# Output projection three units back in place of two, two buffers for attention's parts, and q's norm split over two units

**Profile.** The page is one execution under the profiler, slowest core; times in us unless marked ns, Lnnn a source line. Parts: engine busy times, 40 slices in busy tenths (PEclk is TensorE's granted clock), DMA queues, the critical chain, the costliest instruction groups (busy, mean ns, idle before and its releaser), DMA issues.

```text
span 492.2 us, 8698 instructions
## 1 busy us (share of the span) xinstructions
PE 449.6 (91%) x2129; PEld 203.8 (41%) x2129; DVE 384.2 (78%) x842; ACT 281.9 (57%) x690; POOL 266.3 (54%) x326
## 2 busy tenths in 40 slices
PE   3799999998899999999999999999999999978894
PEld 1255555444344344444444344444444344433452
DVE  4976665467888888888788888887878888888786
ACT  1345453356667666766667666666676667665320
POOL 5733332136665666566666666566666665664300
PEclk9999999999899999999999999999999999999999
DMA  7961002003897987898988877888877887666502
GB/s 241 356 193 65 0 3 83 1 1 83 161 198 166 158 176 153 169 169 167 172 174 170 164 161 160 168 169 168 173 169 166 161 160 143 125 129 118 107 1 85
DMA packets 180518, 68.70 MB, mean 140 GB/s; under 512 B 167632, under 2 KB 167760, under 8 KB 180368
## 3 DMA queue, kind: packets, MB, share of 16 engines
q1 hardware_dynamic: 180496, 68.45, 65.6%
HBM read 26.22 MB, written 1.05 MB: 55 GB/s over the span
## 4 chain that ended last, share of the span: by engine, by line
PE 39%; issue 18%; DVE 16%; ACT 12%; POOL 11%; DMA 1%; POOLq 1%; DVEq 1%; ACTq 0%; SPq 0%
PE o_proj L461 13%; POOL rms L1152 9%; PE scores L325 7%; DVE ring L951 4%; PE o_proj L325 4%; PE pv L325 4%; PE scores L429 4%; DVE attnT L782 3%; ACT attnT L697 3%; ACT stage L679 3%; DVE w_parts L782 2%; DVE stage L957 2%; PE scores L529 2%; PE q_proj L325 2%; ACT ring L684 2%
## 5 line engine op out<-in xcount | busy, mean ns | idle before, releaser
L1192 POOL TENSOR_SCALAR stage<-ring,inv_total 128x512 f16<-128x512 f32 x128 | 96.6, 755 | 125.2 <-DVE inv_total L944 122.5
L684 ACT ACTIVATE ring<-ring,neg_max 128x512 f32<-128x512 f32 x128 | 92.0, 719 | 59.5 <-DVE neg_max L951 59.5
L957 DVE SCALAR_TENSOR_TENSOR stage<-ring,inv_wide,stage 128x512 f16<-128x512 f32 x128 | 108.5, 848 | 20.3 <-POOL stage L1192 19.8
L461 PE MATMUL o_proj<-w_parts,attnT 128*128 128x512 f16 x384 | 88.4, 380 | 19.6 <-DVE attnT L782 19.6
L429 PE MATMUL scores<-kT,qT 128*128 (+1 forms) x384 | 103.5, 381 | 2.1 <-DVE normed L802 2.1
L445 PE MATMUL pv<-ctx_mem,vals 128*128 128x512 f16 x384 | 94.1, 382 | 2.1 <-DMA ctx_mem<-stage 2.1
L951 DVE CUSTOM_DVE_ANT_0 ring<-scores,mask 128x512 f32<-128x512 f32 x128 | 86.7, 678 | 4.3 <-PE scores L429 4.0
L1137 POOL TENSOR_TENSOR w_parts<-stage,w_parts 128x512 f16<-128x512 f32 (+1 forms) x68 | 79.1, 1163 | 3.7 <-issue 1.0
L461 PEld LDWEIGHTS o_proj<-w_parts,attnT 128*128 128x128 f16 x384 | 35.0, 98 | 72.4 <-DVE attnT L782 27.7
L1152 POOL TENSOR_TENSOR rms<-ss_eps,neg_half 128x4 f32<-128x4 f32 x48 | 61.9, 1289 | 4.0
L690 ACT ACTIVATE inv_wide<-inv_total 128x1 f32<-128x1 f32 x128 | 25.8, 202 | 58.7 <-DVE inv_total L944 58.6
(11 more groups left out here) (98 smaller groups left out, 487.7 us busy)
## 6 DMA issues: line engine op xcount, KB each, us to landing
stage<-in_wq SPq DMA_DIRECT2D x36, 256.0 KB, 3.6
stage<-in_wo SPq DMA_DIRECT2D x32, 256.0 KB, 3.7
stage<-in_wk SPq DMA_DIRECT2D x8, 256.0 KB, 6.3
ctx_mem<-stage SPq DMA_TRANSPOSE x128, 3.3
stage<-in_wv SPq DMA_DIRECT2D x4, 256.0 KB, 5.2
ring<-in_wv SPq DMA_DIRECT2D x4, 256.0 KB, 7.3
acc<-in_x SPq DMA_DIRECT2D x1, 1024.0 KB, 10.0
stage<-in_ctx SPq DMA_DIRECT2D x1, 1024.0 KB, 4.9
```

The costliest lines, as they stand in the source:

```text
L461: last = nc.tensor.matmul(OP[:], attnT[:, a, h * P:(h + 1) * P], w_parts[:, o_slot[parity], s, h], start=(h == 0 and n == 0), stop=(h == R ...
L684: nc.scalar.activation(ring[:, h], ring[:, h], ACT.Exp, bias=neg_max[:, h:h + 1], scale=-1.0, accum_out=total[:, h:h + 1]).then_inc(exp_re ...
L957: nc.vector.scalar_tensor_tensor(probs[:, h, LO], ring[:, h], inv_wide[:, h:h + 1], probs[:, h, HI], ALU.mult, ALU.subtract).then_inc(p_lo, 1)
L1192: nc.gpsimd.tensor_scalar(probs[:, h, HI], ring[:, h], inv_total[:, h:h + 1], P_SCALE, ALU.mult, ALU.mult).then_inc(p_hi, 1)
```

**Timings so far.**

| what | value |
|---|---|
| time, median of 3 runs | 494.49 us (493.86 to 494.93) |
| profiled execution | 494.06 us, span 492.2 us |
| TensorE matmul busy | 449.6 us, 91% of the span |
| TensorE weight load busy (beside the matmuls) | 203.8 us, 41% |
| VectorE busy | 384.2 us, 78% |
| ScalarE busy | 281.9 us, 57% |
| GpSimd busy | 266.3 us, 54% |
| packets of the hardware DMA queue | 65.6% of 16 engines' span |

**Computes.**

```python
def attention(h, ctx):                       # h: (2, 256, 512), ctx: (2, 512, 512)
    q = (h @ wq.T)    # 32 heads of 128
    k = (ctx @ wk.T)  # 8 heads of 128, each used by 4 heads of q
    v = (ctx @ wv.T)
    q, k = rmsnorm(q, q_norm_w), rmsnorm(k, k_norm_w)     # over the 128 of a head
    scores = einsum('bhqd,bhkd->bhqk', q, k) / sqrt(128) + mask
    attn = softmax(scores)
    out = einsum('bhqk,bhkd->bhqd', attn, v)
    return out.reshape(B, Q, 32 * 128) @ wo.T

x = x + attention(layernorm(x), ctx)
y = layernorm(x)
dots = softmax(y @ centroids.T / 0.1)        # 64 clusters
hits = dots > 0.01
out = where(any(hits, 1)[:, None] & any(hits, 0)[assignments][None, :], y @ weight.T + bias, 0)
x = x + out
```

**Patch.** The output projection in unit `u` takes the attention of unit `u-3`, and so does its addition to `acc`; `attnT` gets a buffer for even and one for odd units, laid over the unused half of a weight stage. In the last group from its second unit on the projection is two units back again, and its second unit holds one projection more, in slot 0. GpSimd's `inv_rms` for q moves from slot 2 to slot 3, VectorE's `q_norm` from slot 3 to slot 0 of the next unit, `q_high` from slot 0 to 1, `q_low` from slot 1 to 2, and the DMA transpose of q from behind the probabilities of slot 0 to behind those of slot 1.

```diff
-        attnT = sb("attnT", [P, 2, N], F16)
+        attnT = stage[:, WK1, 2 * N:4 * N].bitcast(F16).rearrange("p (b s n) -> p b s n", b=2, s=2)
...
@@ SyncE
-                        if h == 0 and turns_q:
+                        if h == 1 and turns_q:
                             turn_q(u + 2, (tt + 2) % TT, tt % 2)
...
@@ TensorE
-                        last = nc.tensor.matmul(OP[:], attnT[:, a, h * P:(h + 1) * P], w_parts[:, o_slot[parity], s, h],
+                        last = nc.tensor.matmul(OP[:], attnT[:, tt % 2, a, h * P:(h + 1) * P], w_parts[:, o_slot[parity], s, h],
...
+                    prev3 = (g, tt - 3) if tt >= 3 else (g - 1, tt + 1)
...
-                        if h == 2 and past(u, 2):
+                        if last_group and (tt, h) == (1, 0):
+                            o_proj(u - 3, *prev3, (parity + 1) % 2)
+                        if h == 2 and last_group and tt >= 1:
                             o_proj(u - 2, *prev2, parity if tt >= 2 else (parity + 1) % 2)
+                        elif h == 2 and past(u, 3):
+                            o_proj(u - 3, *prev3, parity if tt >= 3 else (parity + 1) % 2)
...
@@ ScalarE
-            def attn_part(u):
+            def attn_part(u, side):
                 act.wait_ge(pv_done, u + 1)
-                if past(u, 1):
-                    act.wait_ge(o_proj_done, u)
-                nc.scalar.activation(attnT[:, HI], PV[:], ACT.Copy,
+                if past(u, 2):
+                    act.wait_ge(o_proj_done, u - 1)
+                nc.scalar.activation(attnT[:, side, HI], PV[:], ACT.Copy,
                                      scale=A_SCALE / (P_SCALE * V_SCALE)).then_inc(attn_hi, 1)
...
-                            attn_part(u - 2)
+                            attn_part(u - 2, tt % 2)
...
-                        if h == 0 and turns_q:
+                        if h == 1 and turns_q:
                             q_high(v - 1, g, tt, tt % 2)
...
@@ VectorE
-                low_part(attnT[:, LO], PV[:], A_SCALE / (P_SCALE * V_SCALE), attnT[:, HI]).then_inc(attn_lo, 1)
+                low_part(attnT[:, side, LO], PV[:], A_SCALE / (P_SCALE * V_SCALE), attnT[:, side, HI]).then_inc(attn_lo, 1)
...
-                        if h == 3 and past(u, 2):
+                        if last_group and (tt, h) == (1, 1):
+                            add_out(u - 3, (tt + 1) % TT)
+                        if h == 3 and last_group and tt >= 1:
                             add_out(u - 2, (tt + 2) % TT)
+                        elif h == 3 and past(u, 3):
+                            add_out(u - 3, (tt + 1) % TT)
...
-                        if h == 3 and has_v:
-                            q_norm(v, (tt + 1) % 2, Q_BANK[tt % 2])
-                        if h == 1 and turns_q:
+                        if h == 0 and turns_q:
+                            q_norm(v - 1, tt % 2, Q_BANK[(tt + 1) % 2])
+                        if h == 2 and turns_q:
                             q_low(v - 1, tt % 2)
...
@@ GpSimd
-                        if h == 2 and has_v:
+                        if h == 3 and has_v:
                             inv_rms((tt + 1) % 2, q_ss, q_eps, q_rms, v)
```

**Forecast.** The prediction took TensorE to bound the loop over units almost alone: 494.5 - 13.5 + 1.5 + 0.5 = 483.0 us, leaned to 482.5 for a loosened VectorE. Range 478.5 to 489 us in 8 cases of 10.

**Effect.** Change in run time: +0.37%.

The changed kernel takes 496.55 us (495.19 to 497.91, 11 runs) against 494.49 us of the kernel before in the same comparison (493.07 to 495.59, 11 runs). The ratio is 1.0037, with a 95% interval of 1.0022 to 1.0052: slower by 0.4%, where 482.5 us had been forecast. The profiled execution took 497.91 us, span 495.8 us; it is the longest of the 11, so the two traces differ by more (3.6 us of span) than the medians do (2.06 us).

What follows compares the result with a forecast made beforehand.

Steps and rivals of the forecast that it cites:

- TensorE bounds the kernel almost alone: Loop over units: TensorE busy 37.9 to 38.9 us of every 40, a unit 10.92 us, about 0.55 us idle.
- its rival: Loop: VectorE, GpSimd and DMA transposes pace units, the projection's wait moves whole to PV; 498 us, slower 0.07.
- The projection's wait goes, 13.5 us: Loop: TensorE's output projection stops waiting for attention's low part, 0.5 us in each of about 27 units.
- 1.5 us for such waits: Loop: some new short waits of PV for transposed probabilities should appear, adding 1.5 us.
- counter-case: Loop: wait moves whole to PV, q's later transpose queue adds 0.1 us a unit; 498 us, slower 0.07.
- With rms and norm moved, the norm's wait of 0.8 us goes: VectorE's norm of q no longer waits for GpSimd's power in the loop, 14 times 0.8 us in 150.
- One projection moves to the last group and costs 0.5 us: Last group: one projection comes from the third unit, TensorE has room, its addition may cost VectorE 0.5 us.

Runs made afterwards that it cites:

- lightened kernels: Changed kernel and kernel before, each with q's rms power replaced by a constant addition and weights' low parts made for 4 of 512 columns: 474.78 and 473.62 us.

**Why the prediction was wrong.**

The prediction said 482.5 us, faster; the kernel took 496.55 us against 494.49, ratio 1.0037. Two questions follow: why the gain stayed away, which the runs answer, and where the 2.06 us more come from, which they do not.

**The main cause.** The loop over units is not paced by TensorE. It is paced by a round of VectorE, ScalarE and GpSimd: mask and exponential, reciprocal, the high part of the probabilities on GpSimd (`p_high`), their low part on VectorE (`p_low`), and the next head. GpSimd also does the power of q's rms and the low parts of the weights between its `p_high`s. The round takes 11.03 us a unit before and 11.01 us after the change; TensorE's 48 matmuls need 10.36 us. Replacing only the power on GpSimd (1.37 us a unit) by an addition of constants (0.56 us) made the changed kernel 477.08 us, TensorE busy 240.0 of 240 us of the loop, where it was busy 229.5. The DMA engines did not hold the pace either: their busy share rose from 0.84 to 0.92 with the faster loop. With the power replaced and the low parts of the weights made for 4 of 512 columns, the kernel before takes 473.62 us with its projection still two units back, and TensorE waits for attention no more in the loop. So the wait that the change removes was left over by the round, and it went as soon as the round was short.

**"TensorE bounds the kernel almost alone."** This step failed. It was read from TensorE's 95% against VectorE's 82% in the loop. But VectorE's remainder was not free: its waits sum to 41.6 us in the 240 us of 160 to 400, all for ScalarE and GpSimd, none for scores. Engines that wait for one another inside a round can pace a kernel at 82% busy. The prediction did name this course as its rival ("paced by the round of VectorE, GpSimd and the DMA transposes") and gave slower 0.07. Rows of the kernel before spoke for it: VectorE's waits did not name TensorE once, while TensorE's only wait named VectorE. Its 10.92 us a unit, read from one distance of four units, are 11.03 over 24.

**"The projection's wait goes, 13.5 us."** The wait went, its time did not. In 160 to 400 us 11.1 us of waiting for the attention part became 10.4 us of waiting for transposes by PV, which is fed by the same round. The move of the projection alone left the loop at 11.03 us a unit. The prediction had 1.5 us for such waits. Its own counter-case named this course, the wait moving whole to PV; its 498 us came from a loss of 0.1 us a unit that did not happen.

**"With rms and norm moved, the norm's wait of 0.8 us goes."** Not so: it is 0.83 us. Both were moved by one slot, so their distance is what it was: a `p_low` and a reciprocal on VectorE against the addition of epsilon and the power on GpSimd. What the move bought VectorE elsewhere (the attention part, 9.1 us in 240, and 4.9 us at `p_low`) it lost at the sum of squares (1.0 to 15.4 us). That loss comes with the moves of q: with them alone the wait is 16.1 us in 160 to 415 us, without them 1.0. The likely reason, argued from the timelines only: `q_low`, the low part of q, which had stood ahead of that sum and covered ScalarE's work, now stands behind it.

**Even without that wait the gain would have stayed away.** With the norm put later, the wait is gone and the kernel takes 493.97 us, the loop 10.99 us a unit. `p_low` grew from 859 to 1027 ns on average, because GpSimd's order (power, `p_high`, weights' low part) was unchanged and `p_low` ends about 0.55 us behind that low part. Moving the rms one slot ahead of its norm did help, to 488.95 us and 10.83 us a unit. The rest returned as a wait of `p_low` for GpSimd (9.7 to 30.6 us in 255), and the power itself took 1.01 us in place of 1.37.

**"One projection moves to the last group and costs 0.5 us."** The runs do not fix this term. From VectorE's part of attention in unit 28 to the end the two traces show 66.7 us before and 68.5 us after the change, and 2.7 us more in the pair of lightened kernels, where the loops are equal. In the last group's second unit of the changed kernel the projections wait 3.6 us for additions to `acc`, and VectorE then waits 2.23 us at one place for scores, as this timeline shows.

```profile
439.69 4.28 PE L461 MATMUL o_proj<-w_parts,stage 128*128 128x512 f16 x12 [2.31 <-DVE acc L973]
...
444.92 0.69 DVE L956 CUSTOM_DVE_ANT_0 ring<-scores,mask 128x512 f32<-128x512 f32 x1 [2.23 <-PE scores L429]
```

But the kernel with q's rms put back in slot 2 has the additional projection too and takes 66.7 us there, and the kernel with q's moves alone has none and takes 67.9 us. TensorE's granted clock from 438 to 446 us is 0.79 in the two that take longer and 1.00 in the other two, but it is 1.00 in both lightened kernels from 404 to 440 us, so it is not all of the difference. With the additional projection in a bank of its own the kernel took 495.41 us, not clearly apart from the changed kernel.

**Where the 0.4% lie** is open. The loop does not hold them. The 2.28 us by which the changed kernel's trace is late at unit 4 are no fixed cost: the kernel with the additional projection in another bank is the same program up to there and reaches unit 4 at 160.78 us, as the kernel before does at 160.76. The changed kernel's trace has a granted clock of 0.94 to 0.95 for TensorE from 100 to 130 us, and the projection of q at 114.01 takes 3.98 us in it; in the other two the clock is 1.00 there and it takes 2.75 us. The projection alone (495.61 us) and q's moves alone (495.3 us) lie 1.0 and 0.7 us above the kernel before, each within its noise; the two together would be most of the 2.06 us, which is argued and not shown.

What also stays open: how much of the kernel before's loop hangs on the power alone. It was taken out together with the low parts there. The kernels with the power replaced also compute with other values of q, and that this leaves the time alone was not tried.

**What to carry to other kernels.**

Before an engine is called the bound, see whether the others wait for it: an engine for which nobody waits is likely a follower, here at 95% busy, and removing its wait then only moves the wait. A wait inside a round can be slack beside another engine's order of work, and two ends of a wait moved by the same slot keep it. Test a suspected round by making one engine's instruction cheap: here a 128x4 operation on GpSimd cut from 1.37 to 0.56 us a unit was worth 19 us of the kernel, and TensorE's projection moved back a unit was worth nothing.

**What the runs showed of the hardware.**

VectorE's `p_low` does not get done beside GpSimd's low part of the weights. `p_low` takes 0.74 us alone, and 1.22 and 1.40 us when the low part runs (less where they overlap less); where it was prolonged, it ended 0.53 to 0.56 us behind the low part's end (257.71 and 258.26 in the changed kernel, 261.82 and 262.36 with the norm later, 226.33 and 226.88 with the rms in slot 2). With the low part cut to 4 columns `p_low`'s mean is 745 ns in the changed kernel and 743 ns in the kernel before. These rows of the changed kernel show one such meeting.

```profile
256.55 1.16 POOL L1146 TENSOR_TENSOR w_parts<-stage,w_parts 128x512 f16<-128x512 f32 x1
...
257.04 1.22 DVE L962 SCALAR_TENSOR_TENSOR stage<-ring,inv_wide,stage 128x512 f16<-128x512 f32 x1
```

The Trainium skill, SBUF — State Buffer, section "SBUF: two separate sides", says that VectorE and GpSimd share a port pair which is an exclusive lock: a VectorE instruction with two SBUF inputs and a GpSimd instruction that reads SBUF exclude each other for the whole instruction. For the low part the trace agrees: `p_low` has two 128x512 inputs in SBUF, and its end is tied to the end of GpSimd's instruction. For the power it agrees only when `p_low` comes first: the power takes 1.37 us in the loop of the changed kernel, where `p_low` starts 0.2 us ahead of it, and 1.01 us with the rms in slot 2, where `p_low` starts 0.2 us behind it and runs inside it in its usual 0.74 us, in all 24 units. That the 0.36 us are time spent waiting for `p_low` is argued from this order. These rows are of the changed kernel and then of the kernel with the rms in slot 2.

```profile
259.33 0.75 DVE L962 SCALAR_TENSOR_TENSOR stage<-ring,inv_wide,stage 128x512 f16<-128x512 f32 x1 [0.41 <-POOL stage L1201]
259.58 1.37 POOL L1161 TENSOR_TENSOR rms<-ss_eps,neg_half 128x4 f32<-128x4 f32 x1
```

```profile
231.16 1.01 POOL L1161 TENSOR_TENSOR rms<-ss_eps,neg_half 128x4 f32<-128x4 f32 x1
231.37 0.74 DVE L962 SCALAR_TENSOR_TENSOR stage<-ring,inv_wide,stage 128x512 f16<-128x512 f32 x1
```

A prolonged `p_low` shows as busy, not as waiting, so that a round's loss can hide in a mean duration.

A GpSimd instruction on 128x4 elements can be dear: over the whole run the power's median is 1477 ns before and 1372 ns after, 1006 ns at the least. The addition that replaced it has a median of 563 ns in the changed kernel, again with `p_low` 0.2 us ahead of it, and 199 ns in the lightened kernel before.

In the changed kernel's last group TensorE's granted clock is 0.79 in the mean of 438 to 446 us, between its levels of 2.4 and 1.2 GHz, and the projection there took 4.28 us in place of 2.76. Ahead of it TensorE had waited 1.33 and 2.31 us for additions to `acc`. A wait alone does not bring this: the kernel before waited 3.06 us ahead of its projection at 437.27 and kept 1.00 from 438 to 446 us.

```profile
438.00:446.00 8.00, 6.31 (x22) 2.60 (x23) 5.37 (x14) 3.72 (x10) 3.83 (x4) 0.79 0.61 116
```
